# Reordering two groups' steps in a four-layer sparse graph attention kernel

### What does this kernel compute?

```python
def layer(x, adj, W, a, slope, bias, elu):
    wh = x @ W
    e = leaky_relu((wh @ a[:64])[:, None] + (wh @ a[64:])[None, :], slope)
    att = softmax(where(adj > 0, e, -big), axis=1)
    h = att @ wh + bias                  # bias in layer 1 only
    if elu: h = jax.nn.elu(h)            # layers 0, 2 and 3
    return layernorm(x + h)              # no scale, no shift
# x = layer 0, 1, 2, 3 in turn; slopes 0.2, 0.01, 0.2, 0.01
```

### What does the change do?

In the layers, TensorE aggregates group i before it transposes and projects group i-1. VectorE combines group i-1 before the edges of group i, and takes its norm statistics before the scans of group i. The rows are no longer centred and scaled by VectorE, but by four ScalarE activations a group, with a scale and an offset that VectorE makes. ScalarE's order of ELU's exponential, slot copies and the copies of the projection stays, with the scaling added.

For layer 0 the marks, the spread of the nodes' own terms and the sum of the rows are made among the batches of the list building, and the slot turns of the first four groups after the last batch, ahead of the flag. The sum of rows takes one matmul on a sum made by VectorE instead of eight matmuls.

```diff
@@ TensorE, list building @@
+                if b == MARK_LAG:
+                    sum_rows(0)
+                elif b > MARK_LAG:
+                    if b == MARK_LAG + 1:
+                        pe.wait_ge(sum_copied, 1)
+                    done = BATCHES[b - 1]
+                    spread_own(0, 0 if b == MARK_LAG + 1 else FIRST[done[0]], FIRST[done[0] + done[1]])
+                if b >= MARK_LAG:
+                    turn_marks(b - MARK_LAG)
+            for g in range(TURN_FIRST):
+                turn_slots(g)
+            turn_marks(GROUPS - 1)
             pe.wait_ge(over_made, 1)
...
@@ TensorE, layers @@
                 for l in range(LAYERS):
-                    spread_own(l)
                     if l >= 1:
+                        pe.wait_ge(own_split, l + 1)
+                        spread_own(l, 0, NCH)
                         sum_rows(l)
-                    if l == 0:
-                        pe.wait_ge(marked, 1)
-                        for g in range(GROUPS):
-                            turn_marks(g)
-                        pe.wait_ge(mark_copied, GROUPS)
-                        turn_slots(0)
                     for i in range(GROUPS + 1):
                         if i < GROUPS:
                             turn_edges(l, i)
-                            if l == 0 and i + 1 < GROUPS:
-                                turn_slots(i + 1)
+                            if l == 0 and i + TURN_FIRST < GROUPS:
+                                turn_slots(i + TURN_FIRST)
                             turn_most(l, i)
+                            aggregate(l, i)
                         if i >= 1 and l < LAYERS - 1:
                             pe.wait_ge(x_made, l * GROUPS + i)
                             turn_rows((l + 1) * GROUPS + i - 1, i - 1, xt_copied)
-                        if i < GROUPS:
-                            aggregate(l, i)
-                        if i >= 1 and l < LAYERS - 1:
                             if i == 1:
                                 pe.wait_ge(sum_copied, l + 1)
                             project_rows((l + 1) * GROUPS + i - 1, l + 1)
...
@@ ScalarE @@
+                def scale_x(l, g):
+
+                    h = g % 2
+                    sc.wait_ge(scaled, l * GROUPS + g + 1)
+                    for j in range(GROUP):
+                        t = nc.scalar.activation(x[:, g * GROUP + j, :], res[:, h, j, :], ACT.Identity,
+                                                 bias=offset[:, h, j:j + 1], scale=stat[:, h, j:j + 1])
+                    t.then_inc(x_made, 1)
+
                 for l in range(LAYERS):
-                    if l == 0:
-                        copy_slots(0)
                     for i in range(GROUPS + 1):
-                        if l == 0 and i + 1 < GROUPS:
-                            copy_slots(i + 1)
+                        if l == 0 and i + TURN_FIRST < GROUPS:
+                            copy_slots(i + TURN_FIRST)
                         if i >= 1:
                             if ELU[l]:
                                 elu_part(l, i - 1)
                             estimate_rstd((i - 1) % 2, GROUP, -2.0, var_made, ln_made, rstd_made, l * GROUPS + i)
                         if i < GROUPS:
                             exponentials(l, i)
+                        if i >= 1:
+                            scale_x(l, i - 1)
                         if i >= 1 and l < LAYERS - 1:
                             copy_xt((l + 1) * GROUPS + i - 1)
                             copy_wh((l + 1) * GROUPS + i - 1, i - 1)
...
@@ VectorE, norm @@
-                    nc.vector.tensor_tensor(y, y, mean_var[:, h, :, 0].unsqueeze(2).broadcast_to([P, GROUP, F]),
-                                            ALU.subtract).then_inc(centered, 1)
...
-                    v.wait_ge(centered, l * GROUPS + g + 1)
-                    nc.vector.tensor_tensor(x[:, g * GROUP:(g + 1) * GROUP, :], res[:, h, :, :],
-                                            st.unsqueeze(2).broadcast_to([P, GROUP, F]), ALU.mult).then_inc(x_made, 1)
+                    nc.vector.scalar_tensor_tensor(out=offset[:, h, :], in0=mean_var[:, h, :, 0], scalar=-1.0, in1=st,
+                                                   op0=ALU.mult, op1=ALU.mult).then_inc(scaled, 1)
...
@@ VectorE, layers @@
                     for i in range(GROUPS + 1):
+                        if i >= 1:
+                            combine(l, i - 1)
                         if i < GROUPS:
                             edges(l, i)
                         if i >= 1:
-                            combine(l, i - 1)
+                            norm_stats(l, i - 1)
                         if i < GROUPS:
                             most(l, i)
                         if i >= 1:
-                            norm_stats(l, i - 1)
+                            norm_rows(l, i - 1)
                         if i < GROUPS:
                             shift(l, i)
-                        if i >= 1:
-                            norm_rows(l, i - 1)
-                        if i < GROUPS:
                             weigh(l, i)
```

More of the change, by code:

```diff
@@ L61 @@
 CENTER = N // 2
+MARK_AT = 256
 BASE = 1800
@@ L91 @@
 TURN = 8
+TURN_FIRST = 4
+MARK_LAG = 4
 TURNS = [(p, min(TURN, GROUP_PAIRS[g][1] - p)) for g in range(GROUPS) for p in range(GROUP_PAIRS[g][0], GROUP_PAIRS[g][1], TURN)]
+TURNS_FIRST = sum(1 for p, n in TURNS if p < GROUP_PAIRS[TURN_FIRST][0])
 TURNS_OF = [[t for t, (p, n) in enumerate(TURNS) if GROUP_PAIRS[g][0] <= p < GROUP_PAIRS[g][1]] for g in range(GROUPS)]
@@ L147, in gat_kernel @@
         sum_wh = sb("sum_wh", [P, F], F32)
+        x_total = sb("x_total", [F, 1], F32)
         arena = sb("arena", [P, 4, N], I32)
@@ L205, in gat_kernel @@
         rstd = sb("rstd", [P, 2, GROUP], F32)
+        offset = sb("offset", [P, 2, GROUP], F32)
         banks = [bank(f"bank{i}") for i in range(8)]
@@ L209, in gat_kernel @@
         turned_ps = banks[0:2]
-        window_ps, own_ps = banks[0], banks[2]
+        window_ps, mark_ps = banks[0], banks[7]
+        own_ps = [banks[6]] + [banks[2]] * (LAYERS - 1)
         most_ps = banks[0][:, 512 - MAXN:512]
-        turn_ps = [banks[1], banks[3]]
+        turn_ps = [banks[1], banks[0], banks[1], banks[3]]
         off_ps = banks[2]
@@ L220, in gat_kernel @@
         slots_loaded = sem("slots_loaded")
-        centered = sem("centered")
         adj_loaded = [sem(f"adj_loaded{i}") for i in range(3)]
@@ L257, in gat_kernel @@
         sum_made = sem("sum_made")
+        total_made = sem("total_made")
         sum_copied = sem("sum_copied")
@@ L281, in gat_kernel @@
         stored = sem("stored")
+        scaled = sem("scaled")
         d_trow = sem("d_trow")
@@ L344, in _ @@
             with sp.Else():
+                sp.wait_ge(slots_copied, TURNS_FIRST)
                 for l in range(LAYERS):
@@ L442, in sum_rows @@
             def sum_rows(l):
-                pe.wait_ge(xt_copied, (l + 1) * GROUPS)
+                pe.wait_ge(total_made, l + 1)
                 pe.wait_ge(wh_copied, (l + 1) * GROUPS)
-                for g in range(GROUPS):
-                    t = nc.tensor.matmul(wh_ps[:, 0:F], xsum[:, g:g + 1].broadcast_to([F, P]), wx[:, l, 0:F],
-                                         start=(g == 0), stop=(g == GROUPS - 1))
-                t.then_inc(sum_made, 1)
+                nc.tensor.matmul(wh_ps[:, 0:F], x_total[:, :].broadcast_to([F, P]), wx[:, l, 0:F],
+                                 start=True, stop=True).then_inc(sum_made, 1)
             pe.wait_ge(loaded, 16 * NLOAD)
@@ L499, in lists, with spread_own, window, turn_marks @@
                     t.then_inc(list_made, 1)
+            def spread_own(l, c0, c1):
+                pieces3 = own3[:, :, :].bitcast(BF16)
+                for c in range(c0, c1):
+                    tiles = TILES_OF_CHUNK[c]
+                    for k in tiles:
+                        at = (PLACE[k] + c - FIRST[k]) * P
+                        t = nc.tensor.matmul(own_ps[l][:, 3 * c:3 * c + 3], inrow[:, at:at + P], pieces3[:, k, 1::2],
+                                             start=(k == tiles[0]), stop=(k == tiles[-1]))
+                if c1 == NCH:
+                    t.then_inc(own_spread, 1)
+            def window(dst, src, a, b, w):
+                n = b - a
+                nc.tensor.matmul(dst[0:n, 0:w], src[:, a:b], ident[:, P - w:P], start=True, stop=True)
+                nc.tensor.matmul(dst[0:n - 1, w + P:2 * w + P], src[:, a + 2:b + 1], ident[:, 0:w],
+                                 start=True, stop=True)
+                return nc.tensor.matmul(dst[0:n, w:w + P], src[:, a + 1:b + 1], ident[:, :], start=True, stop=True)
+            def turn_marks(g):
+                a, b = GROUP_CHUNKS[g]
+                pe.wait_ge(marked, g + 1)
+                if g >= 1:
+                    pe.wait_ge(mark_copied, min(g, GROUPS - 2))
+                at = MARK_AT if g == GROUPS - 1 else 0
```

(96 more changed lines are left out.)

### Where does the old version spend its time?

How to read it: one execution, slowest core, us unless ns; L and a number is a source line. 1 busy time by engine, 2 the same in 40 slices (tenths; PEclk the granted TensorE clock), 3 DMA queues, 4 the chain that set the end, 5 groups by cost and what they waited for, 6 DMA issues and landing times.

```text
span 794.8 us, 8898 instructions
## 1 busy us (share of the span) xinstructions
PE 393.0 (49%) x3134; PEld 337.5 (42%) x3134; DVE 371.0 (47%) x1440; ACT 222.6 (28%) x330; POOL 388.4 (49%) x396
## 2 busy tenths in 40 slices
PE   2537333222178676753076777404766752066443
PEld 1425222211157565643066666404655642065443
DVE  2898778733343445441035555301455541034665
ACT  2749978879302222210001111000111110000110
POOL 0223188887771000006777750477777007777740
PEclk9999999999997555555555555555555555555555
DMA  8985999998120000001222210122222001122210
GB/s 314 428 326 213 391 412 411 409 408 343 16 29 6 8 7 15 7 15 27 29 26 32 40 35 7 25 27 27 27 40 41 14 16 24 27 26 41 40 30 17
DMA packets 21095, 86.92 MB, mean 109 GB/s; under 512 B 6835, under 2 KB 10998, under 8 KB 16694
## 3 DMA queue, kind: packets, MB, share of 16 engines
q1 hardware_dynamic: 10022, 73.70, 23.2%
q0 software_dynamic: 10880, 11.51, 10.0%
q10 hardware_dynamic: 144, 1.08, 0.3%
HBM read 80.90 MB, written 5.37 MB: 109 GB/s over the span
## 4 chain that ended last, share of the span: by engine, by line
PE 35%; DVE 21%; POOL 13%; ACT 11%; issue 9%; DMA 8%; ACTq 0%; DVEq 0%; POOLq 0%
PE bank L589 20%; POOL xg L382 12%; PE bank L438 6%; DMA arena<-in_adj_t 6%; ACT arena L683 4%; PE bank L429 3%; DVE stats L1085 2%; DVE x L1105 2%; DVE ahead L1030 2%; PE bank L548 2%; DVE mean_var L1088 2%; DVE xg L1047 2%; ACT begun L696 1%; ACT ended L697 1%; DMA xg<-table,index 1%
## 5 line engine op out<-in xcount | busy, mean ns | idle before, releaser
L382 POOL DMA_INDIRECT xg<-table,index x340 | 336.7, 990 | 294.5 <-DMA table<-wh 192.9
L589 PE MATMUL bank<-xg,arena 128*128 128x65 f32 x744 | 163.2, 414 | 33.4 <-DVE xg L1047 33.4
L589 PEld LDWEIGHTS bank<-xg,arena 128*128 128x128 f32 x744 | 160.6, 330 | 36.8 <-issue 36.0
L683 ACT ACTIVATE arena<-arena,half 128x4096 bf16<-128x4096 int32 x32 | 118.4, 3704 | 28.8 <-DMA arena<-in_adj_t 28.3
L429 PE MATMUL bank<-packed,x 128*64 128x128 f32 x128 | 34.0, 421 | 69.5 <-DVE x L1105 69.5
L1019 DVE SCALAR_TENSOR_TENSOR edge<-own_slot,xg 128x8 f32<-128x8 f32 (+4 forms) x32 | 5.5, 172 | 133.7 <-DMA xg<-table,index 133.7
L438 PE MATMUL bank<-wx,xt 64*128 64x66 f32 x256 | 63.1, 425 | 2.3 <-ACT xt L660 2.3
L438 PEld LDWEIGHTS bank<-wx,xt 64*128 64x128 f32 x256 | 56.9, 324 | 6.3 <-ACT xt L660 3.7
L1057 DVE TENSOR_TENSOR den<-bank,lonely 128x4 f32<-128x4 f32 x32 | 5.2, 162 | 115.2 <-PE bank L589 115.2
L545 PE MATMUL bank<-packed,edge 128*8 128x32 f32 (+4 forms) x64 | 9.7, 245 | 96.0 <-DVE edge L1021 96.0
L363 POOL TENSOR_TENSOR inrow<-begun,ended 128x256 bf16<-128x256 bf16 (+5 forms) x32 | 29.6, 950 | 48.9 <-ACT ended L697 31.7
(11 more groups left out here) (119 smaller groups left out, 653.8 us busy)
## 6 DMA issues: line engine op xcount, KB each, us to landing
arena<-in_adj_t SPq DMA_DIRECT2D x32, 2048.0 KB, 12.2
xg<-table,index POOLq DMA_INDIRECT x340, 2.7
table<-wh SPq DMA_DIRECT2D x24, 132.0 KB, 1.7
table<-wh ACTq DMA_DIRECT2D x1, 1056.0 KB, 13.4
x<-in_x SPq DMA_DIRECT2D x1, 1024.0 KB, 10.3
out_x<-x SPq DMA_DIRECT2D x8, 128.0 KB, 2.0
slot_row<-in_c_slot_row SPq DMA_DIRECT2D x1, 768.0 KB, 11.5
packed<-in_c_packed SPq DMA_DIRECT2D x1, 343.0 KB
```

Of the source, the lines that this page charges most:

```text
L382: pool.indirect_dma_start(out=xg[:, c, :], out_offset=None, in_=table[l][:, :], in_offset=bass.IndirectOffsetOnAxis(ap=index[:, c:c + 1], ...
L589: t = nc.tensor.matmul(agg_ps[ng % 2][:, j * (F + 1):(j + 1) * (F + 1)], slots_in[:, at:at + P], xg[:, FIRST[k] + c, 0:F + 1], start=(c == ...
L683: nc.scalar.activation(masks[:, k % 2, :], arena[:, k % 3, :], ACT.Sign, bias=half[:, :]).then_inc(mask_made, 1)
```

### How fast was the old version?

| | |
|---|---|
| median of 3 runs | 798.37 us (796.28 to 800.44) |
| the profiled execution's own time | 796.59 us |
| its span | 794.8 us |
| busy: PE / DVE / ACT / POOL | 393.0 / 371.0 / 222.6 / 388.4 us |
| shares of the chain that ended last: PE / DVE / POOL / ACT | 35% / 21% / 13% / 11% |

### Did it help?

New time over old: 1.023, so slower.

The changed kernel takes 817.25 us (median of 8 runs, 815.85 to 818.81) against 798.87 us before (8 runs): a ratio of 1.023, 95% interval 1.0213 to 1.0246. It is 18.4 us slower. The profiled execution took 819.72 us.

A forecast was written before the change was run, and what follows sets the result against it. It took the chain from group to group in the layers as the bound: 798.4 us before, plus 31 lost in the layers, minus 4.5 at the start, gives 825; it predicted 823, 8 in 10 between 807 and 835, slower 0.85.

The forecast's parts named there:

- The main cause: Layers with ELU: the newer group's exponential ends 4.4 us after its aggregation, behind the older group's copies; VectorE's statistics wait.
- The step of layer 2: Layer 2, between aggregations: next one starts 9.4 us after the last instead of 7.9, 1.5 later in each of 6 steps.
- The end of layer 2: Last group of layer 2: loses 2.7 us to the blocked exponential and the row scaling in four ScalarE operations.
- layer 2 as a whole: All of layer 2: 6 x 1.5 us plus 2.7 at its end, a loss of 12 us.
- layer 1: Layer 1, which has no ELU: a loss of 3 us.
- Layer 0: Layer 0: loses the same as layer 2, more in steps with slot copies ahead of ELU: 9 + 3 us.
- Layer 3: Layer 3, without projection: edges and an exposed exponential join VectorE's chain, a loss of 4 us.
- The start: Overflow check to first aggregation: marks and own spreads leave, four groups' slots go ahead of the check; gain 4.5 us.
- The forecast's own way to a faster kernel: If ELU's exponential is not held behind the copies: layers 0 to 2 about 11.1 us a step, kernel about 790; faster 0.10.
- Two rival causes: From the follow-up experiments, no chance given: TensorE's order alone, or row scaling in four ScalarE operations, costs the time.

### Why was the prediction right?

It forecast 823 us, slower, and the kernel took 817.25, against 798.87 before. The cause was right; the loss, 24.6 us forecast and 18.4 measured, was sized a third too large.

- **The main cause was named: ELU's exponential of the newer group stands behind the older group's copies in ScalarE's order.** This is shown. With that exponential alone moved ahead of the copy of the projected rows, the kernel took 788.41 us: the whole loss of 18.4 us is gone, and 10 us more. In the changed kernel VectorE waited 41.0 us for this exponential in the whole span, with the exponential moved 0.3 us. The exponential stood behind the copy of the projected rows before the change too, where VectorE waited 9.7 us for it: ScalarE's order became costly when TensorE put the whole transposing and projecting behind the aggregation and VectorE put the statistics, which need the exponential, ahead of the scans. How much of the cost is due to VectorE's order alone no run shows. ScalarE itself was idle most of that time; it waited for the projection at the head of its list while the exponential's input had been ready for some two and a half us. The Trainium skill says on the page "TensorE: Matmul & The Clock Gate", section "Architectural detail: the array is 16× 32×32, not 1× 128×128", that ScalarE and VectorE are strict FIFO, while TensorE can pull weight loads ahead; by that rule an exponential written behind a waiting copy waits with it, and the trace agrees with 3.9 us from the aggregation's end to the exponential in a step of layer 2, and 1.5 us when it was written earlier.
- **The step of layer 2 was right in its mechanism, its size in part by luck.** The forecast put transposes, copy, projection, copy of rows and exponential, 4.6 us, ahead of the statistics: measured 4.4. In all it put 9.4 us (its terms add up to 9.3) between an aggregation's end and the next one's start, 1.5 more than the 7.9 before: measured 8.9 from the sixth aggregation to the seventh, 0.9 more. The rest of the loss, a step of 12.53 us instead of 11.25, is the aggregation itself, 3.65 us instead of 3.31, which the forecast did not have. The end of layer 2 was forecast to lose 2.7 us and lost 3.2; layer 2 as a whole 12 and 10.8; layer 1 3 and 2.4.
- **Layer 0 came out at 12.0 us as forecast, by other terms.** The forecast had a loss in each of six steps and something more for the slot copies. Measured, the first three steps lost 7.7 us (1.0 of it in the first aggregation, 11.77 us instead of 10.77), the next three nothing, as the slot copies had left them, the last step 1.3 and the end 3.2. That the sum fits is luck.
- **Layer 3 was sized too large: 4 us forecast, 0.8 measured.** The forecast put the edges and the exposed exponential on top of VectorE's chain of a step. In the trace the two edge operations took 0.13 us of the chain, as their records overlap with their neighbours', the exponential (0.42 us) ran on ScalarE beside them and the addition of the residual, and the four small norm operations ran while TensorE turned the maxima (0.61 us). A step came to 10.29 us, against 10.22 before.
- **The start: 4.5 us forecast.** In the profile of the changed kernel the first aggregation came 2.8 us earlier, but with the lists 3.2 us later, so that some 6 us were won behind them. With the preparation of layer 0 alone the first aggregation came 5.5 us earlier and the kernel took 786.99 us, 11.3 less than the 798.3 us of before on that chip. Part of this is the slot copies that left the later steps of layer 0 (11.25 us a step instead of 12.71), which the forecast had counted in the steps. It had said that the slot turns of four groups would stand ahead of the flag: nine pieces of 1.0 us on TensorE and ScalarE do stand in the chain there, but what they replace was longer.
- **The forecast's own way to a faster kernel was right as a mechanism.** It said that without the exponential held back the steps would be about 11.1 us and the kernel about 790: the run with just that took 11.03 us a step and 788.41 us.
- **Two rival causes fell.** With TensorE's old order alone the kernel took 813.77 us; with the rows centred and scaled by VectorE again it took 824.36 us. And the new orders and the row scaling on ScalarE win nothing even where they are not held up: with the exponential moved the kernel takes 788.41 us (787.36 to 789.35), with the preparation of layer 0 and everything else as before 786.99 (785.95 to 788.56), about the same. In the two profiles the gains in layers 0 and 2 (1.1 and 1.4 us) are given back in layers 1 and 3 (2.8 and 1.2).

### What carries over to other kernels?

When work is moved behind another step on one engine, look at every other engine that handles its results in program order: here TensorE's projection moved, and ScalarE's copy of it, unmoved in the source, became a longer wait in front of the next group's exponential, and VectorE, whose scans had covered that wait, now stood behind it. Write down for each engine when each operation can start at the earliest, and put those of the newer item that are ready first ahead of those of the older one that are not. A change of several parts should be taken apart: here a gain of 11.3 us was in one part and a loss of 30.3 us in the other.

### What was not expected of the hardware?

- In the chain, where a piece counts from the end of the one before it, the same 16 matmuls of an aggregation took 3.31 us behind transposes and 3.65 us when TensorE had been waiting; the four transposes took 1.06 us in front of an aggregation and 0.87 behind one. By their own records, which overlap, the transposes took 1.06 us in both places and the aggregation 3.52 and 3.64. So taking the transposes from in front of the aggregation saved 1.06 us there, and gave back 0.34 in the aggregation and 0.87 behind it.
- The four ScalarE activations of 128x64 for a group take 0.425 us each by the page of the profile, but 1.42 us together, as their records overlap.
- The granted clock of TensorE in the records of the changed kernel's profiled execution is 1.000 throughout, but its first aggregation of 54 matmuls took 11.77 us, the time it also took in the run with the exponential moved, where the profile shows 0.50 (1.2 GHz) from 230 us on; before, with 1.00 (2.4 GHz) to 240 us and 0.87 in the ten us after, it took 10.77. In layers 1 to 3 of the kernel before, at 0.50, the same 54 matmuls took 11.77 too. So the record of 1.000 can't be right for that stretch. Of the changed kernel's ten executions six have a mean of 1.000 on record and took 817.6 to 819.72 us, four have 0.64 and took 815.85 to 816.89, so the full clock on record brought no shorter time. The Trainium skill warns on the page "TensorE: Matmul & The Clock Gate", section "Seeing it yourself", that these records have been seen to be unreliable; this trace agrees. In the run with the exponential moved the clock is 1.00 to 220 us and 0.80 from there to 230, some 20 us earlier than before, and the first aggregation lost 1.0 us of what the earlier start had won. No run shows why the clock fell earlier.
